# Two attention blocks in one pipeline: queries of the next pair inside block 2's softmax, values of block 1 on 128 partitions, a late bias product, and a new order

## What was changed

- The rows of the next pair are transposed, and its queries computed and copied out, between the scores of this pair and the transposes of its probabilities. What waited for the output of the pair before (`L4.s_y`) now waits at the scores, and the transposes of the probabilities wait for the next pair's queries. To allow it, `x1` and `h2` become rings of six tiles.
- The values of A and B are masked by two VectorE instructions on 128 partitions in place of four on 64. Each now writes both row groups; the new constant `own` gives zeros where the partition is of the other group.
- The product of bv and Wo, which the first keys waited for, is made behind the first values; the first pair's transposed input waits for it.
- `TURN` gives each step one number, and nearly all places change.

```diff
+RING = 6
-CONST = dict(ident=P, hmask=H, rmask=H // 2, bsel=2, trow=1, power=1, eps0=1, eps1=1)
+CONST = dict(ident=P, hmask=H, rmask=H // 2, bsel=2, trow=1, own=2, power=1, eps0=1, eps1=1)
...
+        "own": np.where(p[:, None] // S == np.arange(2)[None], p[:, None] % S, 2 * S),
...
-        x1 = [sb(f"x1_{k}", [P, D]) for k in range(2)]
-        h2 = sb("h2", [P, D])
+        x1 = [sb(f"x1_{k}", [P, D]) for k in range(RING)]
+        h2 = [sb(f"h2_{k}", [P, D]) for k in range(RING)]
...
 def bvo(n):
                 pe.wait_ge(w_out, 16 * 2)
+                pe.wait_ge(C.s_vs, 2)
...
 def c_k(g):
                     if n == 0:
                         pe.wait_ge(w_keys, 16 * 3)
-                        pe.wait_ge(bvo_ready, 2)
...
 def c_x3t(n):
                 pe.wait_ge(L3.s_out, n + 1)
                 pe.wait_ge(C.s_vs, 2 * n + 2)
-                if n:
-                    pe.wait_ge(L4.s_y, n)
-                tr(C.E[0][:, 0:P], h2[:], ident).then_inc(C.s_x3t, 1)
+                if n == 0:
+                    pe.wait_ge(bvo_ready, 2)
+                tr(C.E[0][:, 0:P], h2[n % RING][:], ident).then_inc(C.s_x3t, 1)
...
 def c_q(g):
                     pe.wait_ge(C.s_x3ts, n + 1)
-                    if g and n:
-                        pe.wait_ge(C.s_zts, 2 * n)
...
 def c_e(n):
                 pe.wait_ge(C.s_qs, 2 * n + 2)
+                if n:
+                    pe.wait_ge(L4.s_y, n)
...
 def c_pt(g):
                     pe.wait_ge(C.s_nrm, 2 * n + 1 + g)
-                    pe.wait_ge(C.s_vs, min(2 * n + 4, 2 * PAIRS))
+                    pe.wait_ge(C.s_qs, min(2 * n + 4, 2 * PAIRS))
...
 def v(a):
-                    for r in range(2):
-                        half = slice(S * r, S * r + S)
-                        t = a.V[n % 2][half, :, :, r]
-                        keep = t[:, :, :, DK0]
-                        ts(keep, a.J[half, H:3 * H].rearrange("p (b j r) -> p b j r", b=2, r=2)[:, :, :, r],
-                           at["trow"][half], None, ALU.is_gt).then_inc(a.s_vk, 1)
-                    for r in range(2):
-                        half = slice(S * r, S * r + S)
-                        t = a.V[n % 2][half, :, :, r]
-                        dve.wait_ge(a.s_vk, 2 * n + 1 + r)
-                        tt(t[:, :, :, 0:DK0], a.J[half, 2 * P:3 * P].rearrange("p (b j k) -> p b j k", b=2, k=DK0),
-                           t[:, :, :, DK0:DK0 + 1].to_broadcast([S, 2, J, DK0]), ALU.mult).then_inc(a.s_v, 1)
+                    t = a.V[n % 2][:].rearrange("p b j r c -> p (b j) r c")
+                    tt(t[:, :, :, DK0], a.J[:, H:3 * H].rearrange("p (q r) -> p q r", r=2),
+                       at["own"].unsqueeze(1).to_broadcast([P, H, 2]), ALU.is_gt).then_inc(a.s_vk, 1)
+                    dve.wait_ge(a.s_vk, n + 1)
+                    tt(t[:, :, :, 0:DK0],
+                       a.J[:, 2 * P:3 * P].rearrange("p (q k) -> p q k", k=DK0).unsqueeze(2).to_broadcast([P, H, 2, DK0]),
+                       t[:, :, :, DK0:DK0 + 1].to_broadcast([P, H, 2, DK0]), ALU.mult).then_inc(a.s_v, 1)
...
-                     "A.gb": gb(L1, lambda n: x1[n % 2][:], (L2.s_y, 1, 2)),
+                     "A.gb": gb(L1, lambda n: x1[n % RING][:], (L2.s_y, 1, RING)),
-                     "B.3gb": gb(L3, lambda n: h2[:], (C.s_x3r, 1, 1), (C.s_x3t, 1, 1)),
+                     "B.3gb": gb(L3, lambda n: h2[n % RING][:], (C.s_x3r, 1, RING), (C.s_x3t, 1, RING)),
...
 TURN = """
-B.pv_0+2 C.den_0+1 B.gb+2 C.qs_1+1 C.den_1+1 C.sub_0+1 A.sub_0+5 B.qk+3 B.pv_1+2 A.qk+6 C.ks_0+5 C.bvo+5 C.q_0+1
-B.z+2 C.q_1+1 B.qkv+3 C.exp_0+1 C.e+1 A.max_1+5 A.nz+6 A.qkv+6 C.ks_1+5 A.sub_1+5 C.sub_1+1 B.max_0+3 B.max_1+3
...
+C.loadf=-6.3703055 A.q0=-6.3054844 A.nz=-6.1218368 A.qkv=-6.1094448 A.kblk=-6.0420715 A.qk=-6.0184605
...
+C.vs_0=-1.6949418 C.vs_1=-1.6383263 C.x3t=-1.5452849 C.x3ts=-1.5259206 C.q_0=-1.4276260 C.q_1=-1.4137967
+C.fadd_0=-1.3939030 C.qs_0=-1.3695548 C.qs_1=-1.3370705 C.max_0=-1.2607535 C.sub_0=-1.2047973
+C.fadd_1=-1.1516795 C.e=-1.1062828 C.sub_1=-1.0563500 C.nrm_0=-1.0069630 C.max_1=-0.8969700 C.den_0=-0.8732043
+C.den_1=-0.8184010 C.nrm_1=-0.7954210 C.exp_0=-0.7161119 C.x3c=-0.6320861 C.y=-0.5068478 C.exp_1=-0.4289615
+C.pt_0=-0.3611464 C.pt_1=-0.3169380 C.zt=-0.2376009 C.pts_0=-0.2276024 C.pts_1=-0.2256845 C.zts_0=-0.2209082
...
```

More of the change, by code:

```diff
@@ L312, in step @@
                         if n:
-                            pe.wait_ge(A.s_v, 2 * n)
+                            pe.wait_ge(A.s_v, n)
                             pe.wait_ge(A.s_cut, 2 * n)
@@ L389, in step @@
                     if hf == 0:
-                        pe.wait_ge(a.s_v, 2 * n + 2)
+                        pe.wait_ge(a.s_v, n + 1)
                     for j in range(4 * hf, 4 * hf + 4):
@@ L413, in b_tr @@
                 if n:
-                    pe.wait_ge(Bc.s_v, 2 * n)
+                    pe.wait_ge(Bc.s_v, n)
                     pe.wait_ge(Bc.s_cut, 2 * n)
@@ L417, in b_tr @@
                     pe.wait_ge(L3.s_xh, n - 1)
-                tr(Bc.J[:, 0:P], x1[n % 2][:], ident)
+                tr(Bc.J[:, 0:P], x1[n % RING][:], ident)
                 tr(Bc.J[:, P:2 * P], cm[:], ident).then_inc(s_xt, 1)
@@ L423, in f1 @@
                 pe.wait_ge(L2.s_out, n + 1)
-                pe.wait_ge(Bc.s_v, 2 * min(n + 2, PAIRS))
+                pe.wait_ge(Bc.s_v, min(n + 2, PAIRS))
                 pe.wait_ge(Bc.s_cut, 2 * min(n + 2, PAIRS))
@@ L790, in step @@
                     dve.wait_ge(a.s_zn, 2 * n + 2)
-                    tt(l.y, a.zn, xs[:, n] if a is A else x1[n % 2][:], ALU.add).then_inc(l.s_y, 1)
+                    tt(l.y, a.zn, xs[:, n] if a is A else x1[n % RING][:], ALU.add).then_inc(l.s_y, 1)
                 return step
@@ L816, in b_am @@
                 dve.wait_ge(L1.s_out, n + 1)
-                dve.tensor_reduce(am1[:], x1[n % 2][:], AX.X, ALU.max, apply_absolute_value=True).then_inc(s_am, 1)
+                dve.tensor_reduce(am1[:], x1[n % RING][:], AX.X, ALU.max, apply_absolute_value=True).then_inc(s_am, 1)
                 dve.wait_ge(s_am, 2 * n + 1)
@@ L924, in x3c @@
                     pool.wait_ge(bvo_ready, 2)
-                tt(x3r[:], h2[:], obias[:], ALU.add).then_inc(C.s_x3r, 1)
+                tt(x3r[:], h2[n % RING][:], obias[:], ALU.add).then_inc(C.s_x3r, 1)
             def c_sub(g):
@@ L959 @@
 TURN = """
-B.pv_0+2 C.den_0+1 B.gb+2 C.qs_1+1 C.den_1+1 C.sub_0+1 A.sub_0+5 B.qk+3 B.pv_1+2 A.qk+6 C.ks_0+5 C.bvo+5 C.q_0+1
-B.z+2 C.q_1+1 B.qkv+3 C.exp_0+1 C.e+1 A.max_1+5 A.nz+6 A.qkv+6 C.ks_1+5 A.sub_1+5 C.sub_1+1 B.max_0+3 B.max_1+3
-C.exp_1+1 B.sub_0+3 B.y3+2 B.e0+3 C.vs_0+2 A.e+5 B.3st+2 C.vs_1+2 B.kblk+3 B.cnt+3 B.f1s+2 A.exp_0+5 C.nrm_0+1
-B.f2s+2 B.sub_1+3 C.k_0+5 C.nrm_1+1 C.k_1+5 B.am+4 B.3xh+2 C.pts_0+1 C.v_0+2 A.gb+4 B.3rstd+2 C.x3c+1 A.cut+6
-A.v+6 C.y+1 A.exp_1+5 B.f1+2 C.pts_1+1 C.st+1 A.m0+5 A.pts_0+5 A.zn+5 A.e0+6 A.y+5 A.pts_1+5 C.v_1+2 B.e+3
@@ new lines @@
+A.cut=-5.8655348 A.e0=-5.8129968 A.m0=-5.7641686 A.v=-5.7500991 C.store=-5.6244090 A.cnt=-5.5866611
+A.max_0=-5.5821687 A.max_1=-5.5178588 A.sub_0=-5.5031429 A.sub_1=-5.3952696 A.e=-5.2258359 A.exp_0=-5.1750322
+C.k_0=-5.0297461 A.exp_1=-4.9916915 A.pt_0=-4.8885878 A.pt_1=-4.8746226 C.ks_0=-4.8690466 A.zn=-4.8606247
+A.y=-4.8313232 A.st=-4.8098507 C.k_1=-4.8078464 A.pts_0=-4.8067054 A.rstd=-4.7877968 A.pts_1=-4.7811586
+C.ks_1=-4.7489393 A.xh=-4.7452811 A.pv_0=-4.7122994 A.pv_1=-4.7005661 B.am=-4.6416778 A.zts=-4.6018643
@@ new lines @@
+A.gb=-4.5362306 A.z=-4.4392811 B.cm=-4.1434801 B.q0=-3.7636904 B.nz=-3.7500964 B.cut=-3.7083840 B.tr=-3.5717464
+B.v=-3.4997647 B.xts=-3.4754257 B.qkv=-3.4084510 B.qk=-3.3349819 B.kblk=-3.2856677 B.e0=-3.2747659
+B.cnt=-3.2611235 B.max_0=-3.2593091 B.sub_0=-3.1510451 B.max_1=-3.0750661 B.sub_1=-3.0612464 B.e=-3.0598206
+B.exp_0=-2.7652889 B.zn=-2.7422978 B.y=-2.6986712 B.st=-2.6905153 B.exp_1=-2.6569182 B.pt_0=-2.6148521
+B.pts_0=-2.5915186 B.xh=-2.5178616 B.pt_1=-2.5015151 B.rstd=-2.4538231 B.pts_1=-2.4300141 B.pv_0=-2.3935222
@@ new lines @@
+B.pv_1=-2.3679680 B.zts=-2.2731037 B.z=-2.2659916 B.gb=-2.2250181 B.y3=-2.1506652 B.3st=-2.1179865
+B.3rstd=-2.1016647 B.3gb=-2.0905110 B.f1=-2.0447336 B.3xh=-2.0148395 C.obias=-1.9378223 B.f1s=-1.9279328
+B.f2s=-1.9273247 B.f2=-1.8885899 B.f3=-1.8386985 C.v_0=-1.8072318 C.v_1=-1.7758337 C.bvo=-1.7331031
+C.vs_0=-1.6949418 C.vs_1=-1.6383263 C.x3t=-1.5452849 C.x3ts=-1.5259206 C.q_0=-1.4276260 C.q_1=-1.4137967
+C.fadd_0=-1.3939030 C.qs_0=-1.3695548 C.qs_1=-1.3370705 C.max_0=-1.2607535 C.sub_0=-1.2047973
@@ L970 @@
+C.fadd_1=-1.1516795 C.e=-1.1062828 C.sub_1=-1.0563500 C.nrm_0=-1.0069630 C.max_1=-0.8969700 C.den_0=-0.8732043
+C.den_1=-0.8184010 C.nrm_1=-0.7954210 C.exp_0=-0.7161119 C.x3c=-0.6320861 C.y=-0.5068478 C.exp_1=-0.4289615
+C.pt_0=-0.3611464 C.pt_1=-0.3169380 C.zt=-0.2376009 C.pts_0=-0.2276024 C.pts_1=-0.2256845 C.zts_0=-0.2209082
+C.zts_1=-0.1903111 C.o_0=-0.1675396 C.o_1=-0.1404375 C.st=0.1958135 C.xh=0.2584186 C.rstd=0.3205016
+C.gb=0.7617832
 """
```

(5 more changed lines are left out.)

## The program it belongs to

```python
def _mha(x, kv, Wq, Wk, Wv, mask, causal):          # block 1, twice
    Q, K, V = (einsum('bsd,hdk->bhsk', t, W) * m for t, W in ((x, Wq), (kv, Wk), (kv, Wv)))
    energy = einsum('bhsk,bhtk->bhst', Q, K)
    lengths = sum(energy[:, :, 0, :] != 0, axis=-1)  # columns at or past it are cut
    ...
    out = einsum('bhst,bhtk->bhsk', softmax(energy / sqrt(dk)), V) * m

x1 = layernorm(x + _mha(x, x, ..., causal=True))
x2 = layernorm(x1 + _mha(x1, context, ...))
q  = layernorm(x2 + (relu(x2 @ fc1_w.T + fc1_b) * mask0 @ fc2_w.T + fc2_b) * mask0)

# block 2
scores  = einsum('bhqd,bhkd->bhqk', (q @ wq + bq) / 8, context @ wk + bk) + bias + bias
ctx     = softmax(scores) @ (context @ wv + bv)      # per head
out     = layernorm(ctx @ wo + bo + q)
```

## Where the time went without the edit

| what | value |
|---|---|
| time, median of three runs (lowest to highest) | 415.03 us (414.77 to 415.96) |
| profiled execution: its own time, its span | 412.68 us, 410.8 us |
| busy over the span: PE, weight load, DVE, ACT, POOL | 347.7, 242.4, 309.3, 235.4, 236.2 us |
| busy from 232 to 256 us (24 us): PE, DVE, ACT, POOL | 23.51, 21.68, 16.66, 17.29 us |
| busy from 352 to 376 us (24 us): PE, DVE, ACT, POOL | 17.18, 16.43, 10.76, 14.27 us |
| granted TensorE clock in those two stretches | 1.00, 1.00 |
| PE's longest wait in the first 64 us, at the product of bv and Wo (line 302), for the DMA of bv | 11.9 us |

### Profiler output for the unedited kernel

The page is one execution under the profiler, slowest core; times in us unless marked ns, Lnnn a source line. Parts: engine busy times, 40 slices in busy tenths (PEclk is TensorE's granted clock), DMA queues, the critical chain, the costliest instruction groups (busy, mean ns, idle before and its releaser), DMA issues.

```text
span 410.8 us, 13138 instructions
## 1 busy us (share of the span) xinstructions
PE 347.7 (85%) x5296; PEld 242.4 (59%) x5296; DVE 309.3 (75%) x897; ACT 235.4 (57%) x561; POOL 236.2 (57%) x372
## 2 busy tenths in 40 slices
PE   2086789999999999999999999999998969695634
PEld 1063454767575858585848585858493928373623
DVE  4036688898989898989898989898988764755241
ACT  1033456585858576766767675858585835464321
POOL 1003434666676767677676767686767574645351
PEclk9999999999999999999999999999999978999866
DMA  6990000010101010101010101010101010100000
GB/s 179 332 328 4 2 2 0 4 53 2 54 8 53 10 51 10 53 10 52 10 53 10 53 9 53 10 53 10 53 10 53 10 53 8 53 8 2 9 9 6
DMA packets 13180, 17.87 MB, mean 44 GB/s; under 512 B 1600, under 2 KB 10176, under 8 KB 13120
## 3 DMA queue, kind: packets, MB, share of 16 engines
q1 hardware_dynamic: 13120, 17.04, 13.3%
HBM read 15.99 MB, written 1.05 MB: 41 GB/s over the span
## 4 chain that ended last, share of the span: by engine, by line
PE 65%; ACT 15%; DVE 8%; issue 4%; POOL 3%; SPq 3%; DMA 2%; POOLq 0%; DVEq 0%
ACT qT L644 8%; PE C_E L535 8%; PE C_E L453 6%; PE C_E L467 6%; PE C_E L526 5%; PE C_E L488 4%; PE C_E L501 4%; PE A_E L362 4%; PE B_E L362 3%; PE B_E L395 3%; ACT A_S L566 2%; PE C_E L512 2%; PE A_X L381 2%; ACT PTc L661 2%; PE A_E L395 2%
## 5 line engine op out<-in xcount | busy, mean ns | idle before, releaser
L899 POOL TENSOR_TENSOR L_ve<-L_mv,cst 128x1 f32<-128x1 f32 x64 | 12.1, 190 | 80.3 <-DVE L_mv L802 80.2
L891 POOL TENSOR_TENSOR A_kblk<-A_qk,cst 128x1024 f32<-128x1024 f32 x16 | 30.3, 1896 | 37.8 <-DVE A_qk L732 37.8
L559 ACT COPY A_qk<-A_J 128x256 f32<-128x256 f32 x16 | 6.0, 372 | 71.8 <-PE A_X L369 67.0
L932 POOL TENSOR_TENSOR Sc<-Sc,mxc 128x512 f32<-128x512 f32 x32 | 33.3, 1042 | 18.6 <-DVE mxc L849 18.6
L644 ACT ACTIVATE qT<-C_E,bq 128x128 f32<-128x128 f32 x128 | 36.0, 369 | 11.4 <-PE C_E L488 11.4
L910 POOL TENSOR_TENSOR L_xg<-L_xh,vec_sb 128x128 f32<-128x128 f32 x64 | 29.1, 455 | 17.3 <-DVE L_xh L811 15.8
L901 POOL TENSOR_TENSOR L_rstd<-L_ve,cst 128x1 f32<-128x1 f32 x64 | 35.2, 549 | 5.0
L467 PE MATMUL C_E<-wv_sb,cTs 128*64 128x512 f32 x128 | 35.2, 628 | 0.8 <-DVE Sc L840 0.8
L941 POOL TENSOR_TENSOR Pc<-Pc,rdc 128x512 f32<-128x512 f32 x32 | 32.8, 1042 | 5.3 <-DVE rdc L859 5.3
L488 PE MATMUL C_E<-x3T,wq_sb 128*128 128x128 f32 x256 | 35.3, 281 | 0.4 <-ACT x3T L636 0.4
L535 PE MATMUL C_E<-wo_sb,C_zT 128*128 128x128 f32 x256 | 33.3, 286 | 1.6 <-ACT C_zT L631 1.4
(11 more groups left out here) (148 smaller groups left out, 976.8 us busy)
## 6 DMA issues: line engine op xcount, KB each, us to landing
f<-in_fs SPq DMA_DIRECT2D x16, 512.0 KB, 3.5
out<-osb SPq DMA_DIRECT2D x16, 64.0 KB, 1.6
xTs<-in_xT SPq DMA_DIRECT2D x1, 768.0 KB, 8.7
xs<-in_x SPq DMA_DIRECT2D x1, 768.0 KB, 10.7
cs<-in_ctxn SPq DMA_DIRECT2D x1, 768.0 KB, 12.5
cTs<-in_ctxT SPq DMA_DIRECT2D x1, 768.0 KB, 9.6
vec_sb<-in_vecs SPq DMA_DIRECT2D x1, 640.0 KB, 6.7
wk_sb<-in_wk SPq DMA_DIRECT2D x1, 512.0 KB, 3.9
```

The source lines that it names most:

```text
L891: tt(a.kblk[:], a.qk[:, 1].unsqueeze(1).to_broadcast([P, 8, P]), at["rmask"].unsqueeze(2).to_broadcast([P, 8, P]), ALU.mult).then_inc(a.s_ ...
L932: tt(v, v, mxc[:, 8 * g:8 * g + 8].unsqueeze(2).to_broadcast([P, 8, S]), ALU.subtract).then_inc(C.s_sub, 1)
```

## Expected

VectorE was taken as the near limit in the middle and chain C's serial loop as the second, near the end. 415 us less 19 us (9 middle, 10 last pairs, start nothing) plus 3 us for order gave 399 us, range 387 to 411.

## On the chip

Faster: a run takes 4.8% less time than it did.

| | before | after |
|---|---|---|
| time, median | 414.90 us (414.44 to 415.96, 4 runs) | 398.60 us (393.19 to 400.14, 4 runs) |
| ratio | | 0.9522, 95% interval 0.9457 to 0.9586 |
| profiled execution: time, span | 412.68, 410.8 us | 397.58, 395.4 us |
| first output of block 2 (its sum with the residual begins) | 94.1 us | 98.0 us |
| the same of the 11th pair | 304.0 us | 298.6 us |

The ratio compares the faster executions (393.19 and 397.58 us after; 399.61 and 400.14 us count as slow), so it is not the ratio of the medians, 0.9607.

A forecast was written before the change was run, and what follows sets the result against it.

The forecast's parts named there:

- The middle, forecast as 9 us: Some 11 middle pairs: about 0.8 us off each, 9 us in all, since VectorE stays close behind.
- the near limit: Middle pairs: VectorE, busy about 19.0 us of each 20.99 us pair, sets the pace; shorter values bring it to about 18.2 us.
- The last pairs, forecast as about 10 us: Last three or four pairs: about 3 us off each, 10 us in all, by taking the query piece out of the loop.
- the loop that was named: Chain C near the end: scores follow scores after 18.74 us, 4.07 us of it between transposed input and scores; second limit.
- give some back: Last pairs: probabilities now wait for the next queries, so the saving is about 3 us each; no separate size given.
- The start, forecast as nothing: Start: bound by chain A's first passes and their layer norms; 0 to 3 us gain counted, put at nothing.
- 3 us for a worse order: Whole kernel: places in the new order that make an engine wait cost about 3 us.
- the 11.9 us wait for bv: Start: this wait ends with the change, but its gain was counted as 0 to 3 us and put at nothing.

The follow-up runs named there:

- the early product: Changed kernel with the product of bv and Wo made ahead of the first keys again, which wait for it: 402.87 us, ratio 0.9732.

## Afterwards

### Why the prediction was right, and where its reason was not

The main cause of the measured 16.3 us between the medians (414.90 to 398.60 us; ratio of the faster executions 0.9522, interval 0.9457 to 0.9586) lies in two stretches. In the middle, the early queries with the new order, and the shorter values on VectorE, together leave TensorE with nothing to wait for: its idle time fell from 0.49 to 0.05 us a pair and a pair from 20.99 to 20.06 us, 9.3 us over ten turns. At the end the last five turns take 10.1 us less. There 4.1 us come in the last turn and are the transposed input, queries and copies, which no longer lie between one pair's output and the next pair's scores; much of the rest is a higher granted clock. The start gives 3.9 us back.

**The middle, forecast as 9 us.** The number held (9.3 us over ten turns), the reason only in part, and so the number in part by luck. The prediction took VectorE, with 19 us of work in a turn of 21 us, as the near limit, so that 0.8 us off VectorE would be 0.8 us off the turn. This is the step that failed. The kernel before had no VectorE on its chain in this stretch: it ran over TensorE and, at the copies of queries and probabilities and the exponentials of chain A, over ScalarE. With the new values alone it took 20.74 us a turn, a gain of 0.25 us, and TensorE still waited 0.40 us a turn for the query copies. The new kernel without the new values took 20.74 us as well, and there VectorE stood on the chain for 9 us on end. The four corners, turn in us:

| | old order, queries late | new order, queries early |
|---|---|---|
| old values | 20.99 | 20.74 |
| new values | 20.74 | 20.06 |

Either part alone gives 0.25 us and both give 0.93 us. So the limits lay close together: the new order lifts one and comes upon VectorE; the new values take VectorE away and the turn falls until TensorE has no gap. The cost of the values was read well: the prediction estimated 0.26 and 0.42 us for the two instructions, the trace has 205 and 425 ns. They replace 2 x (243 + 289) ns, so 0.87 us a pair leave VectorE where 0.77 us had been expected. What now holds is TensorE, which the prediction had not taken as the limit: it alone makes the chain of a turn. No run took work off TensorE, so that part rests on the chain. Of the 0.93 us a turn, 0.44 us are idle time that the trace shows; the other 0.49 us lay in time that reads as busy, and what they were is not shown.

**TensorE's busy share was a poor guide.** Over eight whole turns it read 97.7% before (163.99 of 167.90 us), and yet 0.93 us a turn came off with the same matmuls; after, it reads 99.8% (160.14 of 160.50 us). The weight loads went from 68.9% to 71.4% (115.74 and 114.56 us). Turns come at a rate 4.6% higher; the matmul share rose by 2.2% of itself, that of the weight loads by 3.6%, which is nearer. The Trainium skill, Perfetto Trace Analysis, section Identifying the Most-Contended Engine, says that the matmul busy share doesn't tell how close TensorE is to its limit, and that the share of the weight loads is one of the better measures. These two traces agree in so far as the weight loads' share followed the turn more closely.

**The last pairs, forecast as about 10 us.** Measured 10.1 us, but not as 3 us off each of the last three or four pairs, and so partly by luck. The last five turns, with the granted clock:

| | 1st | 2nd | 3rd | 4th | last |
|---|---|---|---|---|---|
| before, us (clock) | 20.5 (1.00) | 21.9 (0.84) | 19.4 (1.00) | 19.2 (0.91) | 20.7 (0.68) |
| after, us (clock) | 19.7 (1.00) | 19.1 (1.00) | 19.0 (1.00) | 17.3 (1.00) | 16.6 (0.62) |

The last turn is the loop that was named: 4.1 us shorter although the clock was no higher, all of it between the output and the next scores (4.53 to 0.43 us); from the scores to the output it takes 16.17 us in both kernels. In the turns ahead of it, size and mechanism are others. Where the clock was 1.00 in both, they gained 0.8 and 0.4 us. The transposes of the probabilities wait for the next pair's queries, so the piece (4.20 us) still stands on the chain there, now behind the next pair's feed-forward layer and norm in chain B. The prediction said that the probabilities would give some back; before the last turn they give back most of it. The 2nd and 4th turn gained 2.8 and 1.9 us, and most of that can be clock: with the late product alone the old kernel's third turn took 20.8 us at 0.92 and 19.4 us without it at 1.00, 1.4 us for 0.08. By that slope the clock would be worth some 2.8 and 1.6 us (an estimate from these four figures). The clock fell in at least three of the five turns in all four traces of the old order without doubled copies, and only in the last in the two traces with the new order, early queries and new values. TensorE was busy for 17.72 us of the 2nd turn before (clock 0.84) and for 10.92 us of the 4th after (clock 1.00), and why the clock held there is not shown. The new values alone left these turns at 102.7 us in the old kernel, and the early product at 91.5 us in the new one, so neither brought the 10 us.

**The start, forecast as nothing, and 3 us for a worse order.** Measured +3.9 us to the first output, about the size of the 3 us but at one place; in the middle the new order made nothing wait. The late product, put at nothing, helps: 2.4 us in the old kernel (first output 94.1 to 91.7 us), perhaps more, as the granted clock up to there was 0.94 for 1.00 and whole executions at like clocks differ by 5.7 us; and 3.3 us in the new one (101.3 to 98.0 us). The new values helped too, 1.4 us in the old kernel (94.1 to 92.7 us). Most of the 11.9 us wait for bv was hidden. The rest of the change takes back more, some 7.7 us by the sum of these figures of the old kernel (an estimate). A likely reason is that the first pair's probabilities now wait for the second pair's queries, which stand ahead of them on the chain; no run took that wait away by itself. The second pair's rows have to come through chains A and B first: they were copied at 88.1 us, between the first pair's copy at 69.2 us and its output at 98.0 us. TensorE's granted clock over the stretch to the first output was also lower, 0.91 for 1.00; how much of the 3.9 us that is was not measured.

**What the early queries did, and what they did not.** With each query copy made twice (2.9 us more of ScalarE work a pair), the turn grew by 3.2 us in the old kernel and in the new one, and by 2.0 us in both in the turns at a granted clock of 1.00. The copies are therefore no freer than before: made longer, they hold the transposes of the probabilities as they held the scores. They are covered in the middle as long as they are as short as they are. With the copies in two instructions in place of eight, and without their bias, the old kernel's turn fell by only 0.16 us, so the wait at the scores was not the whole limit either.

**What stays open.** The change moves the queries and rearranges all other steps at once. Putting the queries back in the new order gave 28.0 us a turn, since VectorE then stood 5 us a turn at scores that came too late for its program; that run doesn't size the queries' place. How the part of the middle that isn't the values is shared between the place of the queries and the new order is not settled. Only for the last turn does the chain show the missing piece directly. The comparisons of medians are also coarser than the traces: the new kernel with the early product had a span only 2.9 us longer at the same mean clock (0.956), but a ratio of 0.9732 for 0.9522, and two executions of the same kernel at that clock lay 2 us apart.

### To carry to other kernels

Before a busy engine is called the limit, look whether it stands on the chain: an engine at 90% that the chain never crosses gives back little, and starts to count only when the engine ahead of it has been relieved. Where several limits lie within a few per cent, changes can add up to more than their parts, as here (0.25 and 0.25 us alone, 0.93 us together), so time them together as well as alone. Look at start, middle and end apart: the loop of one chain that hides in a full pipeline sets the pace in the last turns, and a deeper lead was followed by a later first output. A piece that is taken out of one wait and put ahead of another still counts where that other wait is on the chain; it is gone for good only where there is no next pair. And compare turns with their granted clock beside them before a gain is put down to the change.

### What the runs showed of the hardware

- A VectorE instruction on 128 partitions with twice the elements in each cost less than two on 64: 425 ns for 128x256 beside 2 x 289 ns for 64x128, and 205 ns for 128x32 beside 2 x 243 ns for 64x16. The second is not only the partitions, as the two are different instructions.
- One ScalarE copy of 128x512 out of PSUM took 597 ns; copies of 128x128 with a bias took 367 ns each by their records. Eight back to back took 2.2 us in the chain, not 2.9 us: the records of neighbours overlap.
- The granted clock read 1.00 (2.4 GHz) or 0.50 (1.2 GHz), and a figure between is the mean over a stretch. It moved a turn visibly: with the old values in the new kernel, the fourth of the last turns took 21.3 us at 0.71, where the new kernel took 17.3 us at 1.00; the two turns before differed by 0.1 us at most.
